# AdaLN block with routed experts: the attention gate folded into v, one operation for the sum with x, a Newton guess in PSUM, and six unread products on TensorE

**Profile.** How to read it: one execution, slowest core, us unless ns; L and a number is a source line. 1 busy time by engine, 2 the same in 40 slices (tenths; PEclk the granted TensorE clock), 3 DMA queues, 4 the chain that set the end, 5 groups by cost and what they waited for, 6 DMA issues and landing times.

```text
span 203.9 us, 4449 instructions
## 1 busy us (share of the span) xinstructions
PE 159.9 (78%) x1017; PEld 134.4 (66%) x1017; DVE 146.7 (72%) x474; ACT 118.6 (58%) x304; POOL 108.8 (53%) x152
## 2 busy tenths in 40 slices
PE   0799950798865955559999999999999999997400
PEld 0555720685845934337889999999998999996300
DVE  2686399438685888468787877888878877883494
ACT  5246900586825332232688888888887888886300
POOL 7005995065937776776745544445554554445410
PEclk9999997579997575555999999999999999999955
DMA  5894755994001111344313122212211372040045
GB/s 167 203 344 137 213 169 169 359 347 103 0 3 52 54 52 52 71 114 107 115 57 81 52 63 55 70 42 65 54 52 50 86 208 61 30 131 17 6 138 171
DMA packets 30521, 22.02 MB, mean 108 GB/s; under 512 B 3207, under 2 KB 29327, under 8 KB 30496
## 3 DMA queue, kind: packets, MB, share of 16 engines
q1 hardware_dynamic: 26640, 16.72, 29.7%
q0 software_dynamic: 2272, 4.24, 6.4%
q10 hardware_dynamic: 1584, 0.79, 1.3%
HBM read 15.85 MB, written 6.34 MB: 109 GB/s over the span
## 4 chain that ended last, share of the span: by engine, by line
PE 63%; DVE 18%; DMA 6%; issue 5%; POOL 4%; SPq 1%; ACT 1%; DVEq 1%; POOLq 0%
PE psum L1275 8%; DVE x L939 5%; PE psum L1039 5%; PE psum L1264 5%; PE psum L1041 5%; PE psum L1040 5%; PE psum L1266 4%; PE psum L1265 4%; PE psum L1245 4%; PE psum L1254 4%; PE psum L1117 4%; POOL xs_rows L514 3%; PE psum L1074 2%; PE psum L1066 2%; PE psum L1172 2%
## 5 line engine op out<-in xcount | busy, mean ns | idle before, releaser
L530 POOL DMA_INDIRECT y_rows<-y,xg x39 | 45.4, 1165 | 46.4 <-ACT y L695 45.6
L514 POOL DMA_INDIRECT xs_rows<-rows,pos_i x32 | 31.6, 987 | 14.4 <-issue 9.0
L1004 DVE TENSOR_TENSOR h2t<-psum,rec 128x512 f32<-128x512 f32 x39 | 27.0, 692 | 15.6 <-PE psum L1041 14.9
L456 POOL TENSOR_TENSOR rec<-raw,rec 128x256 fp32r<-128x256 f32 x32 | 22.5, 748 | 11.3 <-ACT rec L603 11.3
L1264 PE MATMUL psum<-rec,zt_hi 128*128 x78 | 25.7, 329 | 0.9 <-ACT psum L689 0.9
L1275 PE MATMUL psum<-rec,st 128*128 x156 | 23.9, 275 | 0.9 <-DVE y L1024 0.9
L1265 PE MATMUL psum<-rec,zt_lo 128*128 x78 | 22.1, 283 | 0.0
L1039 PE MATMUL psum<-rec,xt 128*128 x39 | 19.7, 505 | 3.0 <-DVE h2t L1004 3.0
L1266 PE MATMUL psum<-rec,zt_hi 128*128 x78 | 22.0, 282 | 0.0
L1275 PEld LDWEIGHTS psum<-rec,st 128*128 128x128 f32 x156 | 20.6, 190 | 1.3 <-issue 1.3
L718 ACT ACTIVATE ht<-psum 128x256 f32<-128x256 f32 x39 | 15.0, 385 | 10.4 <-PE psum L1266 10.1
(11 more groups left out here) (178 smaller groups left out, 374.9 us busy)
## 6 DMA issues: line engine op xcount, KB each, us to landing
xg<-xs_rows SPq DMA_DIRECT2D x39, 65.0 KB, 1.9
raw<-in_L_ffn_w_dram SPq DMA_DIRECT2D x8, 256.0 KB, 4.6
raw<-in_L_ffn_wg_dram SPq DMA_DIRECT2D x4, 512.0 KB
rec<-in_L_ffn_b_dram SPq DMA_DIRECT2D x2, 1024.0 KB, 7.7
raw<-y_rows SPq DMA_DIRECT2D x3, 512.0 KB, 4.5
x<-in_L_attn_x_dram SPq DMA_DIRECT2D x4, 256.0 KB, 4.7
rec<-in_L_ffn_w_dram SPq DMA_DIRECT2D x2, 512.0 KB, 6.8
rec<-in_L_ffn_bg_dram SPq DMA_DIRECT2D x1, 1024.0 KB, 11.3
```

The lines of the kernel that those rows point to most:

```text
L456: ins = nc.gpsimd.tensor_tensor(lo[:, e, half], full[:, e, half], hi[:, e, half].bitcast(F32), ALU.subtract)
L514: nc.gpsimd.indirect_dma_start(xs_rows, bass.IndirectOffsetOnAxis(pos_i[:, n:n + 1].bitcast(U32), axis=0), rows[:, b % 2, j, k], None).the ...
L530: nc.gpsimd.indirect_dma_start(y_rows, bass.IndirectOffsetOnAxis(xg[:, t % XR, AT_TO:AT_TO + 1].bitcast(U32), axis=0), y[:, t % YR], None, ...
L1004: vec.tensor_tensor(x12[:], psum[:, UP], b12, ALU.add).then_inc(m_x12, 1)
```

**Timings so far.**

| | before |
|---|---|
| median of 3 runs | 205.2 us (205.09 to 205.9) |
| the profiled execution | 205.72 us, its span 203.9 us |
| busy: TensorE (PE), VectorE (DVE) | 159.9 us (78%), 146.7 us (72%) |
| busy: ScalarE (ACT), GpSimd (POOL) | 118.6 us (58%), 108.8 us (53%) |
| granted TensorE clock, mean | 0.874 |
| chain that ended last, by engine | PE 63%, DVE 18%, DMA 6%, issue 5%, POOL 4% |

**Reference program.**

```python
mod = (silu(c) @ wmod).reshape(B, 6, 1, 128)
sa, ca, ga, sb, cb, gb = (mod[:, n] for n in range(6))
ga = (2 * (ga >= 0) - 1) * maximum(abs(ga), 0.25)     # gb likewise
h = layernorm(x) * (1 + ca) + sa
q, k, v = h @ Wq + bq, h @ Wk + bk, h @ Wv + bv
s = where(causal, q @ k.T / sqrt(128), -1e30)
e = exp(s - max over the whole sequence's scores)
x = x + ga * ((e / sum of all e) @ v)
h = layernorm(x) * (1 + cb) + sb
logits = h @ gate_w + gate_b
topv, topi = top_k(logits, 2); probs = softmax(topv)
y = sum over the two experts of p * (silu(((h@w1+b1) * (h@w2+b2)) @ wg + bg) @ w3 + b3)
x = x + gb * y
```

**Change tried.** It does five things.

- The attention's gate `ga` is multiplied into v as v leaves PSUM. The bias of v, which was added there, goes into the product in PSUM: GpSimd cuts it into three bf16 parts that add up to it, and one product of ones with the three parts starts each group. v of sequence 0 goes to bank 7. Taking v of 0 waits for `ga`, and v is taken ahead of the logits.
- The attention's result, times 1/sum, is added to x in one operation with one operand in PSUM. The buffer `att` and its operation are gone.
- The guess of 1/sqrt for the second norm, and its product with minus the mean, lie in PSUM, and the last two Newton operations no longer depend on each other.
- The sum and the product of tile 0 stand ahead of the positions of the last sequence, and the four parts of the table of tiles come behind tiles 2, 3, 4 and 6, not 0, 1, 2 and 4.
- TensorE runs four products of 128x512 bf16 that nobody reads behind its first transpose, and two more ahead of the first transposes of the normed x.

```diff
+rs2 = psum[:, 3, T - 2 * NB:T].rearrange("p (a n) -> p a n", a=2)
...
 # VectorE
 def v_take(b):
     dve.wait_ge(v_ps_ready, b + 1)
+    if b == 0:
+        dve.wait_ge(ga_loaded, 16)
     if b >= 2:
         dve.wait_ge(pv_ready, b - 1)
-    vec.tensor_tensor(v[:, b % 2], psum[:, 3].rearrange("p (j d) -> p j d", j=J),
-                      bv_bc[:].unsqueeze(1).to_broadcast([P, J, P]), ALU.add).then_inc(v_ready, 1)
+    vec.tensor_tensor(v[:, b % 2], psum[:, v_in(b)].rearrange("p (j d) -> p j d", j=J),
+                      over_j(ga, b), ALU.mult).then_inc(v_ready, 1)
...
-    vec.scalar_tensor_tensor(out=att[:], in0=psum[:, 7].rearrange("p (j d) -> p j d", j=J),
-                             scalar=rinv[:, 0:1], in1=over_j(ga, b), op0=ALU.mult, op1=ALU.mult) \
-        .then_inc(att_ready, 1)
-    dve.wait_ge(att_ready, b + 1)
-    vec.tensor_tensor(x[:, b], att[:], x[:, b], ALU.add).then_inc(x1_ready, 1)
+    mine = x[:, b]
+    vec.scalar_tensor_tensor(out=mine, in0=psum[:, 7].rearrange("p (j d) -> p j d", j=J),
+                             scalar=rinv[:, 0:1], in1=mine, op0=ALU.mult, op1=ALU.add) \
+        .then_inc(x1_ready, 1)
...
+def refine2_begin(b):
+    guess, shift = rs2[:, 0, rows], rs2[:, 1, rows]
+    vec.scalar_tensor_tensor(out=even, in0=mv[:, 1, rows, 1], scalar=EPS, in1=guess, op0=ALU.add, op1=ALU.mult)
+    vec.scalar_tensor_tensor(out=shift, in0=mv[:, 1, rows, 0], scalar=-1.0, in1=guess, op0=ALU.mult, op1=ALU.mult)
+    vec.scalar_tensor_tensor(out=odd, in0=even, scalar=-0.5, in1=guess, op0=ALU.mult, op1=ALU.mult)
+def refine2_end(b):
+    vec.scalar_tensor_tensor(out=rstd[:, 1, rows], in0=odd, scalar=1.5, in1=guess, op0=ALU.add, op1=ALU.mult)
+    vec.scalar_tensor_tensor(out=nmr[:, 1, rows], in0=odd, scalar=1.5, in1=shift, op0=ALU.add, op1=ALU.mult)
...
 if b == B + 1:
+    expert.load(0)
     xt_rest(0)
     xt_rest(1)
+    first_sum(0)
+    expert.load(1)
+    first_product(0)
 if b >= B:
     positions(b - 2)
     probs(b - 2)
...
-TABLE_AT = (0, 1, 2, 4)
+TABLE_AT = (2, 3, 4, 6)
...
 # TensorE
+def keep_busy(bank, count):
+    for _ in range(count):
+        mm(psum[:, bank, 0:T], ones_bf[:], before[:].unsqueeze(1).to_broadcast([P, J, P]),
+           start=True, stop=True)
+keep_busy(6, 4)
 pe.wait_ge(c_t_ready, 1)
 pe.wait_ge(wmod_loaded, 16)
...
+keep_busy(6, 2)
 turn_x(0)
...
 def project_v(b):
+    acc = psum[:, v_in(b)]
     if b == 0:
         pe.wait_ge(mod_ready, 1)
+        pe.wait_ge(bv_ready, 1)
+    mm(acc, ones_bf[0:3, :], bv_parts[:].unsqueeze(1).to_broadcast([3, J, P]), start=True, stop=False,
+       skip_group_check=True)
     for j in range(J):
-        ins = mm(psum[:, 3, j * P:j * P + P], ht[:, j * P:j * P + P], wv[:], start=True, stop=True)
+        ins = mm(acc[:, j * P:j * P + P], ht[:, j * P:j * P + P], wv[:], start=False, stop=(j == J - 1),
+                 skip_group_check=True)
```

More of the change, by code:

```diff
@@ L90, in adaln_block @@
         bqk = sb("bqk", [P, 2])
-        bv_bc = sb("bv_bc", [P, P])
+        bv3 = sb("bv3", [3, P])
+        bv_cut = sb("bv_cut", [3, P])
+        bv_parts = sb("bv_parts", [3, P], BF16)
+        past = sb("past", [P, 2])
         gate_w = sb("gate_w", [P, E])
@@ L114, in adaln_block @@
         ln_v = sb("ln_v", [P, 2, NB])
-        rs0 = sb("rs0", [P, 2, NB])
+        rs0 = sb("rs0", [P, NB])
         newton_a = sb("newton_a", [P, 2, NB])
@@ L130, in adaln_block @@
         rinv = sb("rinv", [P, 1])
-        att = sb("att", [P, J, P])
         rows = sb("rows", [P, 2, J, K2, RW])
@@ L212, in adaln_block @@
         mod_ready = sem("mod_ready")
-        gates_loaded = sem("gates_loaded")
+        ga_loaded = sem("ga_loaded")
+        gb_loaded = sem("gb_loaded")
+        bv_loaded = sem("bv_loaded")
+        bv_ready = sem("bv_ready")
         w_hi_ready = sem("w_hi_ready")
@@ L236, in adaln_block @@
         rinv_ready = sem("rinv_ready")
-        att_ready = sem("att_ready")
         x1_ready = sem("x1_ready")
@@ L240, in adaln_block @@
         rs2_ready = sem("rs2_ready")
+        newton2_step = sem("newton2_step")
+        shift_ready = sem("shift_ready")
         norm2_ready = sem("norm2_ready")
@@ L301, in turned2_in, with v_in @@
             return (7, 7, 1, 2)[b]
+        def v_in(b):
+            return 7 if b == 0 else 3
         def weights(n):
@@ L331, in _ @@
                     sp.dma_start(bqk[:, n:n + 1], col(w)).then_inc(small_loaded, 16)
-            sp.dma_start(bv_bc[:], row(bv_in).to_broadcast([P, D])).then_inc(small_loaded, 16)
+            sp.dma_start(bv3[:], row(bv_in).to_broadcast([3, D])).then_inc(bv_loaded, 16)
             sp.dma_start(gate_w[:], gate_w_in).then_inc(small_loaded, 16)
@@ L343, in _ @@
             sp.wait_ge(gates_stored, 16)
-            for n, g in enumerate((ga, gb)):
-                sp.dma_start(g[:], gate_rows[:, n].unsqueeze(0).to_broadcast([P, B, D])).then_inc(gates_loaded, 16)
+            sp.dma_start(ga[:], gate_rows[:, 0].unsqueeze(0).to_broadcast([P, B, D])).then_inc(ga_loaded, 16)
+            sp.dma_start(gb[:], gate_rows[:, 1].unsqueeze(0).to_broadcast([P, B, D])).then_inc(gb_loaded, 16)
             w3_v = w3_in.rearrange("e (c p) d -> p c e d", c=FC)
@@ L447, in _ @@
             nc.gpsimd.memset(pad[:, AT_TO:AT_TO + 1].bitcast(I32), 1 << 20).then_inc(pad_ready, 1)
+            for n in range(2):
+                done(nc.gpsimd.tensor_scalar(past[:, n:n + 1], part_f[:], float(n + 1), None, ALU.is_ge))
+            pool.wait_ge(bv_loaded, 16)
+            for n in range(2):
+                done(nc.gpsimd.tensor_copy(bv_parts[:], bv3[:]))
+                done(nc.gpsimd.tensor_scalar(bv_cut[:], bv_parts[:], past[0:3, n:n + 1], None, ALU.mult))
+                done(nc.gpsimd.tensor_tensor(bv3[:], bv3[:], bv_cut[:], ALU.subtract))
+            nc.gpsimd.tensor_copy(bv_parts[:], bv3[:]).then_inc(bv_ready, 1)
             def weights_lo(n):
@@ L464, in refine1 @@
                 rows = slice(first * J, last * J)
-                mv1, guess = mv[:, 0, rows], rs0[:, 0, rows]
+                mv1, guess = mv[:, 0, rows], rs0[:, rows]
                 even, odd = newton_a[:, 0, rows], newton_b[:, 0, rows]
@@ L572, in rsqrt_guess @@
                 act.wait_ge(act_step, lns[0])
-                ac(rs0[:, layer, blocks], ln_v[:, layer, blocks], ACT.Exp, scale=-0.5).then_inc(done, 1)
+                ac(rs2[:, 0, blocks] if layer else rs0[:, blocks], ln_v[:, layer, blocks], ACT.Exp, scale=-0.5) \
+                    .then_inc(done, 1)
             def ht_take(b):
@@ L588, in qk_round @@
                 if b == 0 and n == 0:
-                    act.wait_ge(small_loaded, 80)
+                    act.wait_ge(small_loaded, 64)
                 ac(qk[:, n], psum[:, 1 + n], ACT.Identity, bias=bqk[:, n:n + 1]).then_inc(qk_ready, 1)
@@ L609, in normalise2 @@
             def normalise2(b):
-                act.wait_ge(norm2_ready, b + 1)
+                act.wait_ge(norm2_ready, 2 * b + 2)
                 if b >= 2:
@@ L746, in variances, with refine1 @@
                 ins.then_inc(done_sem, 1)
-            def refine_begin(layer, b, rs_ready):
+            def refine1(b):
                 rows = slice(b * J, b * J + J)
-                guess, even, odd = rs0[:, layer, rows], newton_a[:, layer, rows], newton_b[:, layer, rows]
-                dve.wait_ge(rs_ready, b + 1)
-                done(vec.scalar_tensor_tensor(out=even, in0=mv[:, layer, rows, 1], scalar=EPS, in1=guess,
+                guess, even, odd = rs0[:, rows], newton_a[:, 0, rows], newton_b[:, 0, rows]
+                dve.wait_ge(rs1_ready, b + 1)
+                done(vec.scalar_tensor_tensor(out=even, in0=mv[:, 0, rows, 1], scalar=EPS, in1=guess,
@@ L754, in refine_begin @@
                                               op0=ALU.add, op1=ALU.mult))
                 done(vec.scalar_tensor_tensor(out=odd, in0=even, scalar=-0.5, in1=guess, op0=ALU.mult, op1=ALU.mult))
-            def refine_end(layer, b):
-                rows = slice(b * J, b * J + J)
[L759 to L763, removed]
+                done(vec.scalar_tensor_tensor(out=rstd[:, 0, rows], in0=odd, scalar=1.5, in1=guess,
+                                              op0=ALU.add, op1=ALU.mult))
@@ new lines, in refine1 @@
+                done(vec.scalar_tensor_tensor(out=nmr[:, 0, rows], in0=mv[:, 0, rows, 0], scalar=-1.0,
+                                              in1=rstd[:, 0, rows], op0=ALU.mult, op1=ALU.mult))
+            def refine2_begin(b):
+                rows = slice(b * J, b * J + J)
+                guess, shift = rs2[:, 0, rows], rs2[:, 1, rows]
+                even, odd = newton_a[:, 1, rows], newton_b[:, 1, rows]
+                dve.wait_ge(rs2_ready, b + 1)
+                vec.scalar_tensor_tensor(out=even, in0=mv[:, 1, rows, 1], scalar=EPS, in1=guess,
+                                         op0=ALU.add, op1=ALU.mult).then_inc(newton2_step, 1)
+                vec.scalar_tensor_tensor(out=shift, in0=mv[:, 1, rows, 0], scalar=-1.0, in1=guess,
```

(89 more changed lines are left out.)

**Forecast.** Up to the expert loop, one chain through four attention stages, with VectorE, to GpSimd's sends was taken as the bound; the loop, TensorE. 9.1 + 1.3 + 0.7 + 1 + 0.5 = 12.6 us gave 192.6 us, range 190.2 to 196.5.

**Effect.** Faster: a run takes 3.8% less time than it did.

The changed kernel takes 197.9 us (median of 4 runs, 196.44 to 197.97) against 205.4 us (median of 4, 205.09 to 205.9). The ratio is 0.9616, 95% interval 0.9566 to 0.9665: 3.8% faster. The forecast was 192.6 us with a range of 190.2 to 196.5 us, so the time lies above the range. The profiled execution took 197.97 us, its span is 196.2 us.

What follows compares the result with a forecast made beforehand.

Steps and rivals of the forecast that it cites:

- largest link of the chain: Attention stages: sum with x of sequence 0, 9.10 us, would take 0.75 us with one PSUM operand; 9.1 us off.
- new wait of 2 to 3 us: Expert loop: tile 9 is loaded behind the table's last part, now after tile 6; eats most of the head's gain.
- 0.5 us are kept: Expert loop: last term of the sum, 0.5 us, after the wait at tile 9 eats most of the head's gain.
- the wait of the first sum: Loop's head: the first sum starts 2.0 us after its product ends, and this wait mostly goes.
- The terms up to the loop: Ahead of the expert loop: gains of 9.1, 1.3, 0.7 and 1 us; the loop about 12 us earlier.
- the unread products and the wait for the gate: Kernel's start: the two about cancel, as v of sequence 0 must wait for `ga` until about 20.4 us.
- Sequence 1 was to give 1.3 us: Attention stage of sequence 1: it loses its second operation as well, 1.3 us.
- Taking v ahead of the logits and moving the gap: Attention and routing: v fills a wait, and the gap leaves the path to the ranks, about 1 us.
- The shorter sums of sequences 2 and 3: Attention stages of sequences 2 and 3: each loses 0.7 us, of which the sends see about half.
- GpSimd keeps up: Ahead of the sends: subtractions move with ScalarE's rounding if weights have landed; first send at about 48 us.

**Why the direction was right and the size was wrong.**

**Main cause of the gain: two kinds of VectorE operation no longer have both operands in SBUF, the working memory, while GpSimd subtracts the weights; one operand now lies in PSUM, where TensorE leaves its results.** The forecast took the sum of the attention's result with x, for sequence 0 (9.10 us before), for the largest link of the chain, and said that with one operand in PSUM it would take 0.75 us. It did: 0.75 us, inside 24 subtractions without a pause. With only the sum put back into two operations the second took 8.79 us and the kernel 210.16 us, which includes the loss at the table of tiles that is told below.

**Overlooked: the Newton guess in PSUM is the other half.** The second norm needs 1/sqrt of the variance: ScalarE makes a guess, and a few small VectorE operations, a Newton step, refine it. The forecast gave the move of this guess no term. Before the change its place in SBUF cost nothing, as VectorE came to the Newton operations only when the subtractions were through at 33.64 us:

```profile
36.80 0.15 DVE L753 SCALAR_TENSOR_TENSOR newton_a<-mv,rs 128x4 f32<-128x4 f32 x1
```

Once the sum is short, they fall right among the subtractions. With the guess back in SBUF and all else as changed, the first Newton operation was held for 5.57 us and the kernel took 205.29 us, 7.4 us more than with it in PSUM and the same as before the change to within the measurement (ratio 0.9966, 0.9929 to 1.0003). That total holds the loss at the table of tiles, told below, as well; at the first send of rows, ahead of that loss, this kernel was 3.8 us earlier than before the change. With the guess in PSUM and the sum in two operations the first send was 0.4 us earlier, and with both 11.5 us: the two together bring far more than each alone. So the forecast's 9.1 us for the sum came through because of a part of the change that it did not price, and to that extent by luck.

The Trainium skill, page "SBUF — State Buffer", section "Who interferes with whom", states a rule behind both: a VectorE instruction with two SBUF inputs contends with a GpSimd instruction that reads SBUF, one with at most one SBUF input, outside the two-port modes, does not. The traces agree (0.75 against 9.10 and 8.79 us; 0.15 against 5.57 us). No run took the subtractions away; that they are what holds rests on these pairs and on the hold ending with the run of subtractions, or within 0.6 us of it, in three traces.

**Main cause of the shortfall: the table of tiles, moved behind tile 6.** This is the step of the forecast that failed. It saw that tile 9 can be loaded only behind the table and called it a new wait of 2 to 3 us which eats most of what the loop's head gains, so that 0.5 us are kept. The wait was 2.85 us, so its length was right; what it costs against what the head gains was not. Instead of keeping 0.5 us, head and wait together lost 3.6 us by tile 9 (lead 12.0 us at the first rows of tile 0, 8.4 at tile 9).

Two things were missing. The head had won only 1.3 us by tile 7 (1.8 at the first sum, 0.5 of it lost again), too little to outweigh the wait. And TensorE's granted clock was left out: after these idle 2.85 us, about 1.6 us after TensorE had resumed, it fell, to a mean of 0.57 of 2.4 GHz from 99 to 103 us, that is to 1.2 GHz for most of the stretch, and four products of the output that take 0.45 us in the chain took 0.85. From the sum of tile 7 to that of tile 9 the changed kernel needs 9.71 us, where the kernel before needs 4.80: a loss of 4.9 us, of which about 3.2 are the wait and 1.7 the clock. The split comes from a kernel with twelve unread products in the wait: the rows came no sooner, the clock stayed at full speed, and those two tiles took 8.00 us in the trace; the timed runs did not tell this kernel apart (197.48 against 197.9 us). With the table back behind tiles 0, 1, 2 and 4 the wait and the low clock were gone and the kernel took 193.89 us, 4.0 us less than the changed one. That is inside the forecast's range, and it shows what its time lacked.

The Trainium skill, page "TensorE: Matmul & The Clock Gate", section "What's actually happening", says that the throttled clock is the default state and that activity releases it. By that rule an idle stretch can be paid twice, once as the wait and once in the work behind it, and the trace agrees (2.85 us of wait, then a clock of 0.57).

**At the loop's head the wait of the first sum mostly went, as forecast.** The first rows of tile 0 were transposed 12.0 us earlier, and its first sum started another 1.8 us earlier, where it had stood 2.0 us behind its product. The change also puts the sum ahead of the positions of the last sequence, so this is what the 1.8 us are put down to; no run tried it alone.

**The terms up to the loop added up (forecast 12.1 us, measured 12.0), but not one by one, and that their errors cancel is luck.**
- The forecast let the unread products and the wait for the gate cancel at the start. The sum of sequence 0 started at 24.83 us, not 24.30, so 8.6 us were won there and not 9.1. Without the products it started at 24.59 us.
- Sequence 1 was to give 1.3 us, by losing its second operation. Its stage became 2.8 us shorter (12.4 to 9.6 us). The rest is the clock again: while VectorE stood still, TensorE had nothing to do from 28.5 us on, and it came back with its clock halved for much of the next stretch. The windows of the kernel before (the clock is the third number from the end):

```profile
25.50:34.20 8.70, 2.97 (x12) 1.31 (x9) 8.69 (x1) 0.00 (x0) 8.14 (x12) 0.93 0.59 181
34.20:46.60 12.40, 9.66 (x48) 8.24 (x48) 6.32 (x19) 7.28 (x13) 4.02 (x6) 0.64 1.01 320
```

and of the changed kernel:

```profile
25.50:35.20 9.70, 9.32 (x57) 6.46 (x55) 5.27 (x20) 7.31 (x14) 9.70 (x16) 1.00 0.50 162
```

In the changed kernel the 20 products of the values of sequence 1 took 2.34 us in the chain, before 3.47.

- Taking v ahead of the logits and moving the gap (the difference of the two best logits) were to give about 1 us ahead of the first send, and neither was tried alone. From x of sequence 1 to the first send it is 12.98 us before and 12.85 after: 0.1 us. Operations of the routing still have both operands in SBUF and still meet subtractions; `chosen` took 0.70 us in both kernels, and 0.23 us later, when GpSimd subtracts no more.
- The shorter sums of sequences 2 and 3 were to give 0.7 us. From the first send to the first rows of tile 0 it is 25.14 us before and 24.72 after: 0.4 us.

**GpSimd keeps up, as forecast.** The question was whether its subtractions, which stand ahead of the sends, would hold them once VectorE is faster. They ended at 46.36 us instead of 56.46, since ScalarE's rounding moved with the chain, and the first send was still released by VectorE.

**A rest of 0.8 us is not explained.** Between the tiles 9 and 38 the lead shrinks from 8.4 to 7.6 us, in steps of 0.1 to 0.3 us. The kernel with the early table loses 0.8 us there as well, so it is not the table. With it the account of the traces closes: 12.0 and 1.8 us won, 0.5, 4.9 and 0.8 us lost, 7.6 us at tile 38.

**What to carry to other kernels.**

When one of several operations of the same kind is freed from a conflict, the next of that kind moves into the place where it was: list all VectorE operations with two SBUF operands that will then overlap GpSimd's work, and free them together. When an operation is put off to relieve a busy stretch, look up who waits for its result and how much slack that one had (before the change about 1.1 us at tile 9: its load started at 104.93 us, would have landed 1.9 us later by the median of these loads, and its rows were transposed at 107.96 us). And price an idle stretch of TensorE with the work that follows it at the lower clock: here 2.85 us of waiting cost 4.9 us.

**What the runs showed of the hardware that was not expected.**

- A VectorE operation with two SBUF operands could be held for much longer than one GpSimd instruction: 9.10 us, while the subtractions take 0.69 us each (10.99 us for 16), and 8.79 and 5.57 us in the two variants, each time until the run of 16 was over or up to 0.6 us longer. It is not always so: in a later run of eight, 5.53 us without a pause, the short operations of the routing took 0.70 and 0.62 us each and not 5, and the sum of sequence 1, in another run of eight, took 1.29 us. What decides between the two was not tried.
- A small operation was not spared: one of 128x4 elements, 0.15 us when free, was held to the end of the run as the one of 128x512 was.
- Reductions, variance operations and all that read one operand from PSUM ran at their usual length meanwhile (the maximum over 128x1280 took 1.49 us in the middle of the subtractions, 1.46 us outside). One SBUF operand was not always enough, though: the cast of 128x8 elements `topf<-topi` took 0.76 us among the subtractions in the kernel before and 0.23 us among those of the changed kernel. Why was not tried.
